# Reordering the seven products of a Strassen-like feed-forward, and the places of the sums of weights

## What was changed

The seven products of a layer run in the order C11, S1 T1, C11's end, U2, U3, C12, C21. The streamed quarters are A11, A12 and S3 (A11 and A12 come from the copy of the weights in memory); S1, S2 and S4 are written over quarters of the weights that stay on the chip. The work of ScalarE and VectorE between the products is put in a new order, with the residual path (normalising Z and X1, the sum with x, the turn of x1) one or two products earlier. The four parts of the last product are taken as Q11, Q22, Q12, Q21. In attention the sums go through four places (two old buffers and two halves of the free v buffer) in other turns, the load of y for block 0 moves from turn 1 to turn 11 and that of x to turn 26. The 8 blocks are written out where they were a loop over pairs of blocks; TensorE keeps the loop only for weights that aren't exact in the short form.

```diff
 SUM_KINDS = ("S3", "S1", "S2", "S4")
 SUM_UNITS = LAYERS * HK * len(SUM_KINDS)
-STREAMED = ("S2", "S3", "S4")
-SUM_TURNS = (2, 3, 4, 5, 6, 7, 10, 11, 12, 13, 14, 18, 19, 20, 21, 22, 23, 25, 27, 29, 31, 37, 41, 42, 45, 47, 48, 52, 54,
-             56, 58, 59)
+STREAMED = ("A11", "A12", "S3")
+SUM_TURNS = (2, 3, 4, 5, 10, 11, 12, 13, 18, 19, 20, 21, 25, 27, 29, 31, 37, 38, 41, 42, 45, 47, 48, 52, 54, 55, 56, 57, 58,
+             59, 60, 61)
...
     m_scr = scratch("m_scr", (2, BATCH * HEADS, SEQ), F32)
     y_scr = scratch("y_scr", (QUADS * P, SEQ), F32)
     w_scr = scratch("w_scr", (P, W_ALL), F32)
-    sum_scr = scratch("sum_scr", (LAYERS * len(STREAMED), P, HK * HM), F32)
+    sum_scr = scratch("sum_scr", (LAYERS, P, HK * HM), F32)
...
+        def sum_at(j):
+
+            if j % 4 < 2:
+                return qk[j % 4][:, :]
+            return v_aug[:, :, :, :, :].rearrange("p q t j n -> p (q t j n)")[:, (j % 4 - 2) * HM:(j % 4 - 1) * HM]
+
...
             def store_sum(j):
                 l, kt, kind = j // 16, j % 16 // 4, SUM_KINDS[j % 4]
-                if kind == "S1":
-                    dst = quarter_of_w(l, kt, 1, 0)
+                if kind == "S3":
+                    dst = sum_scr[l, :, kt * HM:(kt + 1) * HM]
                 else:
-                    dst = sum_scr[len(STREAMED) * l + STREAMED.index(kind), :, kt * HM:(kt + 1) * HM]
+                    dst = quarter_of_w(l, kt, *{"S1": (1, 0), "S2": (0, 0), "S4": (0, 1)}[kind])
                 sp.wait_ge(sum_made, j + 1)
-                sp.dma_start(dst, qk[j % 2][:, :]).then_inc(sum_stored[j % 2], 16)
+                sp.dma_start(dst, sum_at(j)).then_inc(sum_stored[j // 2 % 2], 16)
...
                 if t in SUM_TURNS:
                     store_sum(SUM_TURNS.index(t))
-                if t == 1:
+                if t == 11:
                     for i in range(2):
                         sp.wait_ge(part_stored[i], 16 * 2 * (QK // 2) * PROJECTED)
                     load_tail_y(sp, y_scr, tail_in, 0, 0)
+                if t == 26:
                     sp.dma_start(tail_in.x1[:, :, :], x_blk[0]).then_inc(tail_in.x_loaded[0], 16)
...
                     project_y((t - 36) // 2)
                 if t in (51, 53):
                     turn_x1((t - 51) // 2)
-                if t == 62:
+                if t == 63:
...
                 a11, a12, a21, a22 = (quarter_of_w(l, kt, m, k) for m, k in ((0, 0), (0, 1), (1, 0), (1, 1)))
-                dst, prior = qk[j % 2][:, :], qk[1 - j % 2][:, :]
-                if j >= 2:
-                    dve.wait_ge(sum_stored[j % 2], 16 * (j // 2))
+                dst, prior = sum_at(j), sum_at(j - 1)
+                if j >= 4:
+                    dve.wait_ge(sum_stored[j // 2 % 2], 32 * (j // 4))
...
                 dve.wait_ge(sum_made, j + 1)
-                bits = v_aug[:, :, :, :, :].rearrange("p q t j n -> p (q t j n)")[:, 0:HM].bitcast(I32)
+                dve.wait_ge(low_bits_done, 4 * (QUADS - len(AT_W) + sum(c < SUM_TURNS[j] for c in AT_CHECK)))
+                bits = low_bits[:, 0:HM]
                 dve.tensor_scalar(bits, dst.bitcast(I32), LOW_BITS, None, ALU.bitwise_and).then_inc(sum_checked, 1)
                 dve.wait_ge(sum_checked, 2 * j + 1)
                 dve.tensor_reduce(w_bits[:, 2 * QUADS + j:2 * QUADS + j + 1], bits, AX.X, ALU.max).then_inc(sum_checked, 1)
...
-                if t == 60:
+                if t == 62:
                     dve.wait_ge(low_bits_done, 4 * QUADS)
                     dve.wait_ge(sum_checked, 2 * SUM_UNITS)
                     dve.tensor_reduce(row_bits[:, :], w_bits[:, :], AX.X, ALU.max).then_inc(bits_done, 1)
-                if t == 62:
+                if t == 63:
...
+                        if b + 1 == BATCH:
+                            dve.wait_ge(sum_checked, 2 * sum(s <= t for s in SUM_TURNS))
                         check_w(2 * i)
                         check_w(2 * i + 1)
...
-        PRODUCTS = ("A11 B11", "A12 B21", "S1 T1", "S2 T2", "S3 T3", "A22 T4", "S4 B22")
+        PRODUCTS = ("A11 B11", "S1 T1", "A12 B21", "S2 T2", "S3 T3", "S4 B22", "A22 T4")
         NP = len(PRODUCTS)
-        K_C11, K_C11_END, K_Z, K_U2, K_U3, K_C21, K_C12 = range(NP)
-        PRODUCT_BANKS = (BANKS_X, BANKS_Y, BANKS_Z, BANKS_X, BANKS_X, BANKS_X, BANKS_Z)
+        K_C11, K_Z, K_C11_END, K_U2, K_U3, K_C12, K_C21 = range(NP)
+        K_STREAMED = (K_C11, K_C11_END, K_U3)
+        T_OF = {K_Z: 1, K_U2: 2, K_U3: 3, K_C21: 4}
+        PRODUCT_BANKS = (BANKS_X, BANKS_Z, BANKS_Y, BANKS_X, BANKS_X, BANKS_Z, BANKS_X)
         Q11, Q12, Q21, Q22 = range(4)
-        OPERAND_AT = (Q11, Q21, Q11, Q11, Q12, Q21, Q22)
-        OUT_ORDER = (Q11, Q21, Q22, Q12)
+        OPERAND_AT = (Q11, Q11, Q21, Q11, Q12, Q22, Q21)
+        OUT_ORDER = (Q11, Q22, Q12, Q21)
+        OUT_ENDS = (1, 0)
+        LAST_ORDER = (2, 3, 0, 1)
         OPS = LAYERS * NP + len(OUT_ORDER)
         NT = 2 * HT + LAYERS * NP * 2 + CT
         OUT_AT = 2 * HT + LAYERS * NP * 2
         ADDED = (Q11, Q22, Q12)
-        GELUS = (Q11, Q22, Q21, Q12)
+        GELUS = (Q11, Q22, Q12, Q21)
...
-        def blocks(step, fori):
+        def blocks(step):
+
+            for i in range(BLOCKS):
+                step(i, i % 2, divmod(i + 1, BATCH_BLOCKS) if i + 1 < BLOCKS else None)
+
+        def blocks_in_loop(step, fori):
 
             step(0, 0, (0, 1))
...
             def stream(i, n):
-                l, k = n // 3, (K_U2, K_U3, K_C12)[n % 3]
-                old_l, old_k = (n - 2) % 6 // 3, (K_U2, K_U3, K_C12)[(n - 2) % 3]
+                l = n // 3
+                old_l, old_k = (n - 2) % 6 // 3, K_STREAMED[(n - 2) % 3]
                 old_i = i if n >= 2 else i - 1
-                if not (isinstance(old_i, int) and old_i < 0):
+                if old_i >= 0:
                     sp.wait_ge(tile_done, tile_at(old_i, old_l, old_k, 1))
-                sp.dma_start(sums[n % 2][:, :, :].rearrange("p k m -> p (k m)").bitcast(F32), sum_scr[n])\
-                    .then_inc(sums_loaded[n % 2], 16)
+                if STREAMED[n % 3] == "S3":
+                    rows = sum_scr[l].rearrange("p (k m) -> p k m", m=HM)
+                else:
+                    k = HK * (n % 3)
+                    rows = w_scr[:, H_AT[l]:H_AT[l] + HT * HIDDEN].rearrange("p (k m) -> p k m", m=HIDDEN)[:, k:k + HK, 0:HM]
+                sp.dma_start(sums[n % 2][:, :, :].bitcast(F32), rows).then_inc(sums_loaded[n % 2], 16)
...
                 stream(i, 2)
+                stream(i, 3)
                 if not is_zero(i):
                     store(i - 1)
                 if ahead:
                     sp.dma_start(x1[1 - u][:, :, :], x_blk[i + 1]).then_inc(x_loaded[1 - u], 16)
-                for n in range(3, 6):
-                    stream(i, n)
-
...
-                if k in (K_U2, K_U3, K_C12):
-                    n = 3 * l + (K_U2, K_U3, K_C12).index(k)
+                if k in K_STREAMED:
+                    n = 3 * l + K_STREAMED.index(k)
                     pe.wait_ge(sums_loaded[n % 2], 16 * (3 * i + n // 2 + 1))
...
                 return mm
 
-            def out_tiles(i, j):
-
-                pe.wait_ge(added, added_at(i, 1, Q11, j))
+            def out_tiles(i, r):
+
+                j, fresh, final = OUT_ORDER[r] % 2, r < 2, r >= 2
+                if fresh:
+                    pe.wait_ge(added, added_at(i, 1, Q11, j))
                 dst = bank[BANKS_Y[j]]
-                for r in (2 * j, 2 * j + 1):
-                    pe.wait_ge(op_lo_done, OPS * i + LAYERS * NP + r + 1)
-                    for s in range(HK):
-                        for a in range(2):
-                            mm = out_part(i, dst[:, a * DIM:(a + 1) * DIM], r, s, a,
-                                          r == 2 * j and s == 0 and a == 0, r == 2 * j + 1 and s == HK - 1 and a == 1)
-                    if r == 0:
-                        mm.then_inc(out_read, 1)
-                mm.then_inc(tile_done, 1)
-
...
-            def last_tiles(i, j):
-
-                for a in range(2):
-                    n = 2 * j + a
+                pe.wait_ge(op_lo_done, OPS * i + LAYERS * NP + r + 1)
+                for s in range(HK):
+                    for a in range(2):
+                        mm = out_part(i, dst[:, a * DIM:(a + 1) * DIM], r, s, a,
+                                      fresh and s == 0 and a == 0, final and s == HK - 1 and a == 1)
+                if r == 0:
+                    mm.then_inc(out_read, 1)
+                if final:
+                    mm.then_inc(tile_done, 1)
+
+            def last_tiles(i, r, a):
+
+                n, fresh, final = 2 * (OUT_ORDER[r] % 2) + a, r < 2, r >= 2
+                if fresh:
                     if n < 2:
                         pe.wait_ge(added, added_at(i, 1, Q11, n))
                     else:
                         pe.wait_ge(gelu_done, gelu_at(i, 1, Q21, n - 2))
-                    for r in (2 * j, 2 * j + 1):
```

(210 more changed lines are left out.)

3 lines of the change are left out of this document (removed).

## The computation

```python
def _binlinear(x, W, b):
    Wb = alpha * sign(W)                       # alpha: mean |W| of each row
    return jnp.einsum('btc,oc->bto', x, Wb) + b
...
att = jax.nn.softmax(jnp.einsum('bhtd,bhsd->bhts', q, k) * scale, axis=-1)
y = jnp.einsum('bhts,bhsd->bhtd', att, v)
...
def _L0_ffn_ref(x, w1_w, w1_s, w2_w, w2_s, h1_w, h1_s, h2_w, h2_s, w3_w, w3_s):
    h = jax.nn.silu(_tlin(x, w1_w, w1_s)) * _tlin(x, w2_w, w2_s)
    h = jax.nn.gelu(_tlin(h, h1_w, h1_s), approximate=False)   # 1024 x 1024
    h = jax.nn.gelu(_tlin(h, h2_w, h2_s), approximate=False)   # 1024 x 1024
    return _tlin(h, w3_w, w3_s)
...
x = x + _layernorm(attn(_layernorm(x)))
x = x + _layernorm(ffn(_layernorm(x)))
```

## The kernel as it stood

| | us |
|---|---|
| median of 3 runs | 1247.05 (1240.68 to 1247.28) |
| the profiled execution | 1239.36, span 1237.7 |
| TensorE busy | 1146.8 (93%) |
| ScalarE busy | 918.5 (74%) |
| VectorE busy | 753.5 (61%) |
| GpSimd busy | 80.9 (7%) |
| DMA, mean | 135 GB/s over the span |

### Its profile

One profiled execution on the slowest core, in us unless ns is written; L12 is line 12 of the kernel. 1 busy time (PEld: TensorE's weight loads), 2 busy tenths in 40 slices (PEclk: granted clock), 3 DMA queues, 4 the chain that ended last, 5 costly groups with the idle time before them and its releaser, 6 DMA issues.

```text
span 1237.7 us, 22032 instructions
## 1 busy us (share of the span) xinstructions
PE 1146.8 (93%) x8241; PEld 777.0 (63%) x8241; DVE 753.5 (61%) x1165; ACT 918.5 (74%) x1218; POOL 80.9 (7%) x140
## 2 busy tenths in 40 slices
PE   6799999999999938798999999999999999999997
PEld 4233333333333202223999999989999989999997
DVE  7355434543455134894776777768767677686666
ACT  6789999999999928597666676656656666666565
POOL 6000000000010000000001000000000000101000
PEclk9799999999999969799999999999999999999999
DMA  5989767976887666663232430433323303333131
GB/s 193 226 208 228 184 104 189 228 184 110 187 204 189 104 170 138 199 133 130 86 127 80 137 121 19 140 120 101 123 71 137 122 20 137 122 118 105 35 120 53
DMA packets 67049, 167.13 MB, mean 135 GB/s; under 512 B 10102, under 2 KB 27126, under 8 KB 60774
## 3 DMA queue, kind: packets, MB, share of 16 engines
q1 hardware_dynamic: 66636, 165.12, 49.5%
q10 hardware_dynamic: 288, 0.39, 0.2%
HBM read 122.18 MB, written 52.40 MB: 141 GB/s over the span
## 4 chain that ended last, share of the span: by engine, by line
PE 34%; ACT 7%; DVE 7%; issue 5%; DVEq 0%; ACTq 0%
PE ffn_ps L1861 20%; PE ffn_ps L1874 5%; PE ffn_ps L1799 4%; PE ffn_ps L1800 4%; DVE op_lo L2115 2%; ACT op_hi L1976 2%; ACT feed L2005 1%; ACT o_sb L2011 1%; ACT zn L2011 1%; ACT feed L1988 1%; DVE feed L2126 1%; DVE feed L2136 1%; DVE feed L2146 1%; PE side_ps L1774 0%; DVE feed L2133 0%
## 5 line engine op out<-in xcount | busy, mean ns | idle before, releaser
L1279 ACT ACTIVATE probs<-s_ps 128x1024 f32<-128x1024 f32 x512 | 475.8, 1101 | 66.8 <-PE s_ps L1124 66.2
L1138 PE MATMUL y_ps<-probs,v_st 128*17 128x512 f32 x2048 | 274.8, 609 | 38.5 <-DVE y_sb L1304 37.6
L1861 PE MATMUL ffn_ps<-op_hi,W 128*128 128x256 f32 x1024 | 241.2, 280 | 4.1 <-DVE feed L2152 4.1
L1861 PE MATMUL ffn_ps<-op_lo,W 128*128 128x256 f32 x1024 | 240.5, 279 | 0.0
L2115 DVE TENSOR_TENSOR op_lo<-feed,op_hi 128x1024 fp32r<-128x1024 f32 x144 | 174.7, 1222 | 95.8 <-ACT op_hi L1976 95.8
L1124 PEld LDWEIGHTS s_ps<-q_st,k_st 50*128 50x128 f32 x1024 | 88.5, 187 | 210.2 <-ACT probs L1279 169.3
L1124 PE MATMUL s_ps<-q_st,k_st 50*128 50x512 f32 x1024 | 207.3, 471 | 8.0 <-DVE y_ps L1513 7.5
L1861 PE MATMUL ffn_ps<-op_hi,sums_of_w 128*128 128x256 f32 x768 | 187.2, 284 | 12.6 <-ACT feed L1992 12.6
L1861 PEld LDWEIGHTS ffn_ps<-op_hi,W 128*128 128x128 f32 x1024 | 193.2, 189 | 5.6 <-DVE feed L2152 5.3
L1861 PEld LDWEIGHTS ffn_ps<-op_lo,W 128*128 128x128 f32 x1024 | 191.8, 187 | 0.3
L1861 PE MATMUL ffn_ps<-op_lo,sums_of_w 128*128 128x256 f32 x768 | 186.0, 283 | 0.0
(11 more groups left out here) (198 smaller groups left out, 1296.6 us busy)
## 6 DMA issues: line engine op xcount, KB each, us to landing
sums_of_w<-sum_scr SPq DMA_DIRECT2D x48, 1024.0 KB, 5.0
k_st<-qk_scr SPq DMA_DIRECT2D x90, 128.0 KB, 6.3
q_st<-qk_scr SPq DMA_DIRECT2D x90, 128.0 KB, 6.8
w_scr<-ffn_w SPq DMA_DIRECT2D x16, 704.0 KB, 7.0
W<-w_scr SPq DMA_DIRECT2D x16, 704.0 KB, 5.6
y_scr<-y_sb SPq DMA_DIRECT2D x32, 256.0 KB, 2.3
qk_scr<-y SPq DMA_DIRECT2D x24, 256.0 KB, 6.3
qk_scr<-sums SPq DMA_DIRECT2D x24, 256.0 KB, 6.9
```

What stands on the lines that cost most here:

```text
L1138: i = pe.matmul(y_ps[32 * j:32 * j + VCOLS, :], v_st[g % 2][:, s, VCOLS * j:VCOLS * (j + 1)], probs[(PAIRS * turn + j // 2) % PROBS][:, j ...
L1279: act.activation(probs[a % PROBS][:, :, :], s_ps[a % 3][:, :, :], ACT.Exp, scale=SCALE)\
L1861: mm = pe.matmul(dst[:, a * HB:(a + 1) * HB], w, part[slot][:, kt // 2, cols].bitcast(form), start=(fresh and kt == 0 and a == 0 and part ...
```

## Forecast, written ahead of the run

Attention was taken as paced by ScalarE's exponentials, the second half by TensorE. The terms 18 + 11 + 3 + 4.5 - 2 = 34.5 us came off 1247 us, giving 1212 us; the stated prediction was 1211 us, range 1198 to 1226 us.

## Measured

The kernel now needs 2.4% less time.

The changed kernel takes 1215.16 us (median of 4 runs, 1213.99 to 1216.99), the one before 1246.97 us: a ratio of 0.9758, with a 95% interval of 0.9725 to 0.9791. The profiled execution has a span of 1213.6 us, 24.1 us under that of before. The medians differ by more, 31.8 us, because the profiled execution of the kernel before (1239.36 us) was one of its shortest.

A forecast was written before the change was run, and what follows sets the result against it.

The forecast's parts named there:

- 18 us from attention: Attention's sums of weights: TensorE's 20.7 us wait for the copy of y_ps, of which 18 us counted as gained.
- 16.5 us from the feed-forward: Second half: 11 + 3 us for the new order, 4.5 us for blocks written out, less 2 us given back.
- the other waits for stores (13.3 and 5.8 us) held nobody else for long: Attention: VectorE's other waits for stores, 13.3 and 5.8 us, were said to delay no other engine for long.
- the load of y in turn 1: Attention: loads of y and x issued in turn 1, behind which VectorE waits 23.1 us for its store to leave.
- The copies of U2: Second half: TensorE waits 12.6 us for copies out of banks U3 wants; ScalarE's earlier normalising lets each follow its product.
- the additions into C22: Second half: TensorE waits 4.1 us for these additions, among the waits the new order was to shorten.
- the loop's edges: Second half: TensorE waits 3.5 us there; blocks written out drop that, and 1 us at the first block.
- the wait for the low part of y: Second half: TensorE waits 1.8 us for it, among the waits listed before the new order.
- the residual path stands between products that have slack: Second half: the moved residual path was said to stand between products with slack; no loss was counted for it.
- The tight place: Second half: C21's GELU must leave its banks while C12's sum is made into T1; 2 us given back.
- slower alternative: Late y load and written-out code's fetches only move the stall, C21's GELU stalls blocks: about 1255 us; chance slower 0.03.
- Streamed quarters in shorter rows: Second half: streamed quarters come in shorter rows, but each has three or four products of 3.8 us to land.

## Looking back

### Why the prediction was right in sum and wrong in its parts

The main cause of the measured 31.8 us (1246.97 to 1215.16 us) is the sums of weights in the last batch of attention: with four places and other turns, VectorE's copy of y out of its bank is held up far less by waits for stores that stand ahead of it in the queue, and TensorE waits 9.8 us for these copies in all, where it waited 37.6 us. With the attention part alone the kernel took 1211.22 us against 1243.68 us (ratio 0.9727, 0.9700 to 0.9754). With the feed-forward part alone it took 1245.51 us (ratio 1.0017, 0.9998 to 1.0036), so that part gained nothing.

The prediction was 1211 us, from 1198 to 1226 us, made of 18 us from attention and 16.5 us from the feed-forward. The measured 1215.16 us is 4 us over the forecast and inside the range, but that is luck: attention gave more than was counted and the feed-forward nothing, and the two errors nearly cancel. By the medians of the two parts run alone they are 32.5 us gained in place of 18 and 1.8 us lost, within the noise, in place of 16.5 gained; the shares below are those of the profiled executions, which differ by 24.1 us and not by 31.8.

- **Attention, counted at 18 us, gave 30.7 us.** The mechanism was right: a store late behind a burst of loads, VectorE waiting for its place, the copy of y queued behind, TensorE idle for 20.7 us. The step that failed is the statement that the other waits for stores (13.3 and 5.8 us) held nobody else for long. The one of 13.3 us ended at 493.9 us. Behind it VectorE still had four sums and a reciprocal in its queue before the copy, and TensorE waited 11.7 us for that copy until 504.1 us. This is in the trace of the kernel before:

```profile
504.12 1.91 PE L1138 MATMUL y_ps<-probs,v_st 128*17 128x512 f32 x8 [11.73 <-DVE y_sb L1304]
```

  20.7 + 11.7 = 32.4 us of such stops were there. All of TensorE's waits for these copies fell from 37.6 to 9.8 us, and ScalarE's exponentials waited 30.9 us less for their scores.

- **Which part of the attention change did it.** The prediction named the load of y in turn 1 as what delays the store, and the places as what gives slack. Both are true, in unequal shares: the loads moved alone gave 7.7 us (1235.95 us, ratio 0.9943), the places and turns alone 24.5 us (1219.13 us, ratio 0.9806). With the loads moved alone VectorE still waited 14.4 us for that store. With the places and turns alone it still waited 13.3 us, but behind a copy of y and not ahead of it; the next copy was late by what the wait had held up, and TensorE waited 10.1 us for it where it had waited 20.7 us. So the stall shrank more by slack between a store and the reuse of its place, and by the wait's coming right behind a copy, than by less traffic. How much of it is the four places and how much the new turns stays open.

- **The removed waits of TensorE in the feed-forward: right.** The copies of U2 were counted at 11 us and gave 10.2 (12.6 to 2.4 us); the additions into C22 gave all of their 4.1 us, as C12 now stands between U3 and C21; the loop's edges gave 3.5 us (6.3 to 2.8 us); the wait for the low part of y, 1.8 us, went too. That is 19.6 us, where 18.5 us were counted. No run takes these apart.

- **The new waits: wrong, and the failed step is "the residual path stands between products that have slack".** TensorE now waits 20.8 us in front of the last product, where it waited 0.3 us, and 4.0 us in front of the turn of x1: 24.5 us against the 2 us that the prediction gave back. The feed-forward came out 6.6 us longer in the trace (662.4 against 655.8 us) where 16.5 us were to be gained. The products do have slack. ScalarE's queue, which runs in order, has not: X1's normalising was put two products earlier, to a point where VectorE has not quite finished the statistics and GpSimd has still to work on them, so ScalarE stops for 3.6 us or more in each block and takes the GELUs and high parts of the last operands with it. ScalarE stops about as long for Z's factors (3.0 to 4.6 us a block), but TensorE waits only 2.4 us behind that: what counts is which work stands behind the stop. With X1's part of the path put back late the wait before the last product fell to 5.7 us and the kernel to 1199.79 us (ratio 0.9636). With fixed factors in the same place, so that only the wait for GpSimd was gone, the kernel took 1191.70 us (ratio 0.9578).

- **The tight place that the prediction did name** was C21's GELU, which must clear its banks for the next layer's first product, at 2 us and at 3 us per block in its slower alternative. After the change no matmul waits for it. C21 as the last product may cost something: 5.7 us in front of the last product were left when X1's part of the residual path stood late, and 7.1 us with the fixed factors.

- **Streamed quarters in shorter rows** were right to be left out of the sum. No matmul waits for the load of a streamed quarter in the trace; those of A11 and A12 land after 5.2 us (median) where the quarters before took 5.0 us.

- **About a quarter of the 3.6 us is made by where the work was moved.** GpSimd's first operation on X1's statistics took 0.20 us before and 1.09 us in every block after, because it now starts together with one of VectorE's subtractions. The Trainium skill, GPSIMD Engine Reference, Specifications, says that GpSimd's interfaces to SBUF are shared with VectorE, with contention for its instructions that have two inputs in SBUF. By that rule the trace agrees: GpSimd's operation ends with VectorE's op_lo<-feed,op_hi (779.84 and 779.77 us), whose two inputs lie there. The loss by this alone was not measured by a run.

### What to carry to other kernels

A wait costs what stands behind it in its engine's queue. So follow every wait for a store to the next operation that another engine needs, however many operations lie between, and put such waits right behind that operation and not ahead of it. When a step is moved earlier in an in-order queue, check that its inputs exist by then: an engine with 25% idle time (ScalarE here) still stalls the engine that sets the pace when its idle time is taken at the wrong place. Time the halves of a combined change alone, as a gain in one may hide a loss in the other; here the same change with the second half of its residual path left late was 15.4 us faster (1199.79 against 1215.16 us, on two chips whose kernels before took 1245.20 and 1246.97 us).

### What the runs showed of the hardware

- **A small GpSimd operation can be held for several VectorE operations in a row.** In the first block after, on Z's statistics, VectorE ran four 128 x 1024 operations with two inputs in SBUF back to back, from 598.30 to 602.90 us, and GpSimd's operation on 128 x 4 elements took 4.42 us, ending with them. The same operation took 0.20 us beside an idle VectorE (708.04 us of the kernel before). The power, 1.01 us, ran its usual time beside VectorE's addition with one input in PSUM (779.69 us).

```profile
598.30 1.20 DVE L2150 TENSOR_TENSOR op_lo<-feed,op_hi 128x1024 fp32r<-128x1024 f32 x1
...
601.68 1.22 DVE L2175 TENSOR_TENSOR feed<-feed 128x1024 f32<-128x1024 f32 x1
```

```profile
598.54 4.42 POOL L1700 TENSOR_TENSOR ln_std<-ln_mean_var,ln_eps_row 128x4 f32<-128x4 f32 x1 [48.37 <-DVE ln_mean_var L2134]
```

  It is not always held so long. In the third block VectorE ran the same four operations (764.02 to 768.62 us), and GpSimd's first three took 1.09, 1.18 and 1.87 us; what decides this isn't shown. The long hold came in two of seven blocks (4.42 and 4.49 us), and they are the two in which TensorE waited 1.2 us for the copies of U2.

```profile
764.18 1.09 POOL L1700 TENSOR_TENSOR ln_std<-ln_mean_var,ln_eps_row 128x4 f32<-128x4 f32 x1 [38.67 <-DVE ln_mean_var L2134]
765.23 1.18 POOL L1701 TENSOR_TENSOR ln_neg_mean<-ln_mean_var,ln_minus 128x4 f32<-128x4 f32 x1
766.49 1.87 POOL L1703 TENSOR_TENSOR ln_rstd<-ln_std,ln_power 128x4 f32<-128x4 f32 x1
```

- **Issuing a store takes longer behind a burst.** Before, the issue of the store behind the burst of loads took 5.11 us where its like takes 0.32 us, and its place was free only 16 us after the issue began (432.97 to 449.38 us). With only the loads of y and x moved away from in front of it, its issue took 0.35 us; after the whole change none of those to sum_scr took over 0.35 us.

```profile
432.97 5.11 SPq L996 DMA_DIRECT2D sum_scr<-pj_qk  x1
```

- **The stall lowered TensorE's granted clock.** Between 425 and 450 us it was 0.80 of full speed before, with TensorE busy for 12.29 of 25 us, and 1.00 after, with 24.94 of 25 us busy. TensorE stopped near 437.3 us at a granted clock of 1.00, and the clock was 0.50 (1.2 of 2.4 GHz) from 442.5 to 462.5 us, also after TensorE had gone on at 458.0 us. The lines are two of before and one of after:

```profile
425.00:450.00 25.00, 12.29 (x82) 3.40 (x76) 1.85 (x4) 14.49 (x16) 0.00 (x0) 0.80 0.88 153
460.00:462.50 2.50, 2.50 (x12) 0.51 (x12) 1.59 (x3) 1.75 (x2) 0.00 (x0) 0.50 0.97 284
```

```profile
425.00:450.00 25.00, 24.94 (x168) 6.76 (x166) 13.41 (x23) 25.00 (x29) 0.00 (x0) 1.00 0.99 226
```

  The columns are the stretch, its length, the busy time of TensorE, its weight loads, VectorE, ScalarE and GpSimd, the granted clock, the share of the DMA engines and GB/s.
